# A graph network kernel: the order of work in its setup and between its layers, and who supplies half of the destination one-hots

## What was changed

- In layer 0 the destination one-hots of odd units alone are stored. In layer 2 they alone are loaded; for the even units VectorE compares anew (`destination_hot`) into the same buffer, and ScalarE widens either.
- In the setup the norm's constants are made in three lots in place of two, ahead of more of the sorting. The rests of the rows move from VectorE to GpSimd, and the sorting of block 0 stands no longer between them.
- Between layers 0 and 1 the rounded copies move from ScalarE to VectorE, the rests from GpSimd to VectorE, and TensorE waits for the rests unit by unit.
- Between layers 1 and 2 the first source and destination one-hots are made ahead of the parts of the table, one destination load is issued ahead in place of two, and the first loads of sources wait for the stored table rows.
- After each layer TensorE waits for the sums themselves, no more for VectorE's later signal; in layer 2 the groups are spread from the third unit on; two of the tail's row additions come before the last sums.

```diff
--- before.py
+++ after.py
...
@@ -459,8 +460,8 @@
         NV = len(UNITS_POST)
         CONSTS = 13
         CLEARED = 4
-        SOONER = 4
-        ROW_PARTS = (slice(0, SOONER * STEP), slice(SOONER * STEP, TILES))
+        ROW_LOTS = (0, 2, 4)
+        ROW_PARTS = (slice(0, 2 * STEP), slice(2 * STEP, 4 * STEP), slice(4 * STEP, TILES))
         MARGIN = 40
         APART = 7
         FB_ALL = GROUPS * WINDOWS
@@ -532,7 +533,8 @@
         part = lambda k: slice(k * F, (k + 1) * F)
         def place(layer, k):
 
-            return (k + 1) * NB[layer] * U // NG[layer] - 1
+            ahead = (0, 0, 2)[layer]
+            return ahead + (k + 1) * (NB[layer] * U - ahead) // NG[layer] - 1
 
         PLACES = [[place(layer, k) for k in range(NG[layer])] for layer in range(LAYERS)]
 
...
@@ -829,7 +835,7 @@
                     c = Count(sp, layer, b, first)
                     for u in range(U):
                         if layer == 0:
-                            if b < STORED:
+                            if b < STORED and u % 2:
                                 store_dst(b, u)
                             store_near(b, u)
                             if u == 2 and b < STORED:
@@ -848,7 +854,7 @@
                         if u >= 2 or not first:
                             sp.wait_ge(src_hot_ready, c.unit(u - 2, since=2))
                             load_unit(b, u)
-                        if b * U + u >= 3:
+                        if b * U + u >= 3 and u % 2 == 0:
                             load_dst(b * U + u - 1)
                         k = group_at(2, b * U + u + 1)
                         if k is not None:
@@ -862,6 +868,8 @@
                     sp.wait_ge(code_T_stored, 32 * STORED)
                     sp.wait_ge(edges_in, EDGE_LOADS + 32)
                     sp.wait_ge(near_widened, 2 * NB[1] * U)
+                    for k in range(2):
+                        sp.wait_ge(y_stored[k], 16 * len(range(k, NE[1], 2)))
                     for u in range(2):
                         load_unit(0, u)
 
...
@@ -898,8 +906,7 @@
                     for k in range(2):
                         sp.wait_ge(parts_stored[k], 16 * len(range(k, NE[1], 2)))
                     sp.wait_ge(unit_summed, U * (OFF[1] + NB[1]))
-                    for n in range(2):
-                        load_dst(n)
+                    load_dst(1)
                     sp.wait_ge(sums_ready, 2)
                     for e in EARLY[1]:
                         sp.dma_start(htab[:, in_unit(e.v), :], parts_tab[:, in_unit(e.v), :]).then_inc(parts_loaded, 16)
@@ -971,25 +978,15 @@
             nc.gpsimd.affine_select(out=below[:, :], in_=below[:, :], compare_op=ALU.is_gt, fill=0.0,
                                     base=0, pattern=[[1, P]], channel_multiplier=-1).then_inc(consts, 1)
 
-            def row_rest(v):
-                pool.wait_ge(first_part, v + 1)
-                nc.gpsimd.tensor_tensor(htab2[:, in_unit(v), 1, :], h_u[v], htab2[:, in_unit(v), 0, :].bitcast(fp32), ALU.subtract)\
-                    .then_inc(rest_made, 1)
-
             def clear_sums(layer):
 
                 for i, v in enumerate(ORDER[1] if layer == 1 else range(NV)):
                     own = tiles_of(v)
                     if layer == 1:
                         pool.wait_ge(sums_ready, 2)
-                    if layer == 0 and i >= 3:
-                        row_rest(i - 3)
                     pool.wait_ge(products_done, layer * NV + i + 1)
                     nc.gpsimd.memset(agg[:, own[0] * P:(own[-1] + 1) * P], 0.0).then_inc(sums_cleared, 1)
                 nc.gpsimd.memset(agg[:, TILES * P:], 0.0).then_inc(sums_cleared, 1)
-                if layer == 0:
-                    for v in range(NV - 3, NV):
-                        row_rest(v)
 
             def table_complete(layer):
                 if layer == 2:
@@ -1013,6 +1010,12 @@
                 for own, value in runs(values):
                     last = nc.gpsimd.memset(limits[:, k, own], float(value))
             last.then_inc(cleared, 1)
+
+            for i in range(STEPS):
+                for h in range(2):
+                    pool.wait_ge(h_ready[h], 2 * i + 2)
+                    nc.gpsimd.tensor_tensor(htab2[:, tiles(i, h), 1, :], hslot[i % ROW_SLOTS][h],
+                                            htab2[:, tiles(i, h), 0, :].bitcast(fp32), ALU.subtract).then_inc(rest_h[h], 1)
 
             def add_rows(z, v):
                 n = len(tiles_of(v))
@@ -1092,16 +1095,11 @@
                 act.wait_ge(code_T_stored, 32 * STORED)
                 for k in range(2):
                     act.wait_ge(near_stored[k], near_stores(k))
-                for v in range(NV + 1):
-                    if v < NV:
-                        act.wait_ge(rows_biased, v + 1)
-                        for j, t in enumerate(tiles_of(v)):
-                            last = nc.scalar.activation(h_u[v][:, j, :], h_u[v][:, j, :], ACT.Relu, scale=has[:, t:t + 1])
-                        last.then_inc(rows_scaled, 1)
-                    if v > 0:
-                        act.wait_ge(rows_scaled, v)
-                        nc.scalar.activation(htab2[:, in_unit(v - 1), 0, :], h_u[v - 1],
-                                             ACT.Copy).then_inc(first_part, 1)
+                for v in range(NV):
+                    act.wait_ge(rows_biased, v + 1)
+                    for j, t in enumerate(tiles_of(v)):
+                        last = nc.scalar.activation(h_u[v][:, j, :], h_u[v][:, j, :], ACT.Relu, scale=has[:, t:t + 1])
+                    last.then_inc(rows_scaled, 1)
 
             def standard_deviation(layer, i):
                 own = in_unit(ORDER[layer][i])
@@ -1258,10 +1256,10 @@
             make_std(0)
 
             for i in range(STEPS):
-                if i == 2:
-                    make_std(1)
-                if i in (0, SOONER):
-                    act.wait_ge(norm_ready, 1 if i == 0 else 2)
+                if i + 1 in ROW_LOTS[1:]:
+                    make_std(ROW_LOTS.index(i + 1))
+                if i in ROW_LOTS:
+                    act.wait_ge(norm_ready, ROW_LOTS.index(i) + 1)
                 own = hslot[i % ROW_SLOTS]
                 if i >= ROW_SLOTS:
                     act.wait_ge(rows_stored[i % ROW_SLOTS], 32 * (i // ROW_SLOTS))
@@ -1335,7 +1333,10 @@
                                 act.wait_ge(y_stored[k], 16 * len(range(k, NV, 2)))
                         if not (first and u < 2):
                             act.wait_ge(unit_summed, c.unit(u - 2))
-                        act.wait_ge(dst_loaded[u % 2], 16 * ((b * U + u) // 2 + 1))
+                        if u % 2:
+                            act.wait_ge(dst_loaded, 16 * ((b * U + u) // 2 + 1))
+                        else:
+                            act.wait_ge(dst_hot_ready, (b * U + u) // 2 + 1)
                         nc.scalar.activation(dst_wide[u % 2][:, 0:m, :], dst_slots[u % 2][:, 0:m, :], ACT.Copy)\
                             .then_inc(dst_wide_ready, 1)
                         act.wait_ge(unit_picked, c.unit(u, since=2))
@@ -1559,6 +1560,8 @@
                     if s == 0 and pair >= 2:
                         pe.wait_ge(block_added, OFF[1] + 2 * (pair - 1))
                     to = pair_ps[pair % 2]
+                    if pair == 0 and s < PAIR - 1:
+                        pe.wait_ge(rest_made, [v for v in range(NV) if PAIR_UNITS[s][-1] in tiles_of(v)][0] + 1)
                     if PAIR_UNITS[s][-1] >= TILES if n < PAIRED else s == U - 1:
                         pe.wait_ge(spills_copied, pair + 1)
                     if n < PAIRED and s == PAIR - 1:
...
@@ -1699,9 +1704,11 @@
                                 unit_turns(i, early_turn_ps, h_e[0]).then_inc(again, 1)
                                 pe.wait_ge(again, first + 15)
                                 unit_y(i, early_y_ps, turned[0]).then_inc(again, 1)
+                    pe.wait_ge(sums_ready, layer + 1)
 
                 weight = (w1, w2, wu)[layer]
-                pe.wait_ge(sums_ready, layer + 1)
+                pe.wait_ge(block_added, OFF[layer] + NB[layer])
+                pe.wait_ge(group_added, GOFF[layer] + NG[layer])
                 if layer == 2:
                     for i in range(NE[2], NV):
                         unit_products(2, i, post_ps[i - NE[2]]).then_inc(products_done, 1)
@@ -1771,13 +1778,6 @@
                 chained(lambda: V.reciprocal(rstd[0][:, own], std[:, own]))
                 V.scalar_tensor_tensor(out=nmr[0][:, own], in0=mean[:, own], scalar=-1.0, in1=rstd[0][:, own],
                                        op0=ALU.mult, op1=ALU.mult).then_inc(norm_ready, 1)
-
-            def rests(i, layer, value):
-
-                for h in range(2):
-                    dve.wait_ge(h_ready[h], i * 2 + (layer * 2 * STEPS + 2))
-                    V.tensor_tensor(htab2[:, tiles(i, h), 1, :], value[h], htab2[:, tiles(i, h), 0, :].bitcast(fp32), ALU.subtract)\
```

(107 more changed lines are left out.)

## The program it belongs to

```python
h = jnp.maximum(_layernorm(x), 0.0)
# first network, layer twice: W1 with a relu after it, then W2
msg = h[src] @ W.T + b
out = segment_sum(msg, dst) / jnp.maximum(cnt, 1.0)[:, None]
x = x + out
h = jnp.maximum(_layernorm(x), 0.0)
# second network
m = jax.nn.relu(concatenate([h[src], edge_emb_W[edge_type]], -1) @ msg_W.T + msg_b)
out = h + (segment_sum(m, dst) / jnp.clip(deg, 1.0)[:, None]) @ upd_W.T + upd_b
x = x + _layernorm_affine(out, ln_g, ln_b)
```

## The kernel as it stood

| | before |
|---|---|
| time, median of 3 | 1567.81 us |
| profiled execution, own time | 1568.69 us |
| its span | 1566.9 us |
| mean granted TensorE clock | 0.963 |
| PE / PEld busy | 1316.1 us (84%) / 1210.5 us (77%) |
| DVE busy | 1096.4 us (70%) |
| ACT busy | 1200.0 us (77%) |
| POOL busy | 1019.6 us (65%) |
| DMA moved | 320.98 MB, 205 GB/s |

### Profiler output for the unedited kernel

One profiled execution on the slowest core, in us unless ns is written; L12 is line 12 of the kernel. 1 busy time (PEld: TensorE's weight loads), 2 busy tenths in 40 slices (PEclk: granted clock), 3 DMA queues, 4 the chain that ended last, 5 costly groups with the idle time before them and its releaser, 6 DMA issues.

```text
span 1566.9 us, 35151 instructions
## 1 busy us (share of the span) xinstructions
PE 1316.1 (84%) x13033; PEld 1210.5 (77%) x13033; DVE 1096.4 (70%) x2405; ACT 1200.0 (77%) x1381; POOL 1019.6 (65%) x1015
## 2 busy tenths in 40 slices
PE   0488878888888898688999999669999999999993
PEld 0378868877887888467777777569999999899992
DVE  7799999999999998222445334456676777677775
ACT  6578888887798897857888788547677877778773
POOL 1447755667676752877777777367767767667761
PEclk9899999999999999899999999889999999999997
DMA  6355555555556423575556565669989998899982
GB/s 176 112 193 182 204 201 195 190 198 196 193 194 215 162 91 116 144 215 144 165 165 179 165 180 160 215 193 281 299 271 287 290 302 257 293 288 279 281 258 64
DMA packets 208680, 320.98 MB, mean 205 GB/s; under 512 B 31336, under 2 KB 151816, under 8 KB 208504
## 3 DMA queue, kind: packets, MB, share of 16 engines
q1 hardware_dynamic: 180856, 261.99, 51.3%
q0 software_dynamic: 27648, 56.68, 13.7%
HBM read 216.55 MB, written 102.00 MB: 203 GB/s over the span
## 4 chain that ended last, share of the span: by engine, by line
PE 27%; DVE 25%; issue 13%; POOL 10%; ACT 10%; DMA 10%; DVEq 4%; SPq 1%; ACTq 0%; POOLq 0%
PE banks L1375 27%; POOL rows_all L1008 10%; DVE region_b L1850 4%; DMA dst_slots<-dst_tab 4%; DMA rows_all<-table,src_all 4%; DVE dst_hot L1850 3%; ACT near_wide L1312 3%; DVE src_hot L1850 2%; DVE src_in_all L1850 1%; DVEq L2392 1%; DVE region_b L1882 1%; ACT dst_wide L1339 1%; ACT hslot L1073 1%; DVE hot L1850 1%; DMA region_b<-group_types 1%
## 5 line engine op out<-in xcount | busy, mean ns | idle before, releaser
L1008 POOL DMA_INDIRECT rows_all<-table,src_all x864 | 967.4, 1120 | 467.7 <-issue 263.2
L1292 ACT ACTIVATE near<-banks 128x1024 fp32r<-128x1024 f32 (+2 forms) x288 | 237.5, 856 | 88.2 <-PE banks L1375 85.8
L1312 ACT ACTIVATE near_wide<-near_in 128x1024 fp32r<-128x1024 uint8 (+1 forms) x288 | 238.6, 886 | 66.9 <-PE banks L1375 66.3
L1375 PE MATMUL banks<-near,htab 128*128 128x256 f32 x1764 | 280.6, 298 | 0.0
L1339 ACT ACTIVATE dst_wide<-dst_slots 128x1792 fp32r<-128x1792 bf16 (+1 forms) x120 | 190.6, 1588 | 93.7 <-DMA dst_slots<-dst_tab 86.9
L1375 PE MATMUL banks<-near_wide,htab 128*128 128x512 f32 x882 | 230.5, 412 | 10.1 <-ACT near_wide L1312 10.0
L1375 PEld LDWEIGHTS banks<-near,htab 128*128 128x128 f32 x1764 | 232.2, 194 | 3.7
L1297 ACT ACTIVATE near_bytes<-near 128x1792 uint8<-128x1792 f32 (+1 forms) x144 | 229.2, 1591 | 4.6
L1375 PE MATMUL banks<-hot,rows_all 128*128 128x128 f32 x1728 | 216.0, 279 | 12.3 <-DMA rows_all<-table,src_all 12.3
L1375 PEld LDWEIGHTS banks<-hot,rows_all 128*128 128x128 f32 x1728 | 208.5, 196 | 16.2 <-issue 14.5
L1375 PE MATMUL banks<-type_rows,region_b 128*128 128x128 bf16 x1132 | 199.8, 221 | 9.4 <-DVE region_b L2316 9.4
(11 more groups left out here) (235 smaller groups left out, 1903.5 us busy)
## 6 DMA issues: line engine op xcount, KB each, us to landing
dst_slots<-dst_tab SPq DMA_DIRECT2D x60, 448.0 KB
dst_slots<-dst_tab SPq DMA_DIRECT2D x60, 384.0 KB
near_in<-near_tab SPq DMA_DIRECT2D x108, 192.0 KB, 2.7
dst_tab<-dst_hot SPq DMA_DIRECT2D x40, 448.0 KB
near_tab<-near_bytes SPq DMA_DIRECT2D x72, 224.0 KB
dst_tab<-dst_hot SPq DMA_DIRECT2D x40, 384.0 KB
rows_all<-table,src_all POOLq DMA_INDIRECT x864
near_tab<-near_bytes SPq DMA_DIRECT2D x72, 192.0 KB
```

Source lines behind the costliest of these rows:

```text
L1008: nc.gpsimd.indirect_dma_start(out=to[:, c, :], out_offset=None, in_=tab[layer], in_offset=bass.IndirectOffsetOnAxis(ap=cols[:, c:c + 1], ...
L1292: nc.scalar.activation(near[slot][:, at:at + own, :], near_ps[h][:, 0:own, :], ACT.Copy)\
L1312: nc.scalar.activation(wide_piece(n, h), near_slot(n)[:, :, at:at + size, :].rearrange("p b j f -> p j b f"), ACT.Copy).then_inc(near_wide ...
L1375: return nc.tensor.matmul(to, left, right, start=start, stop=stop)
```

## On the chip

Run time went down by 0.9%.

The changed kernel took 1556.18 us (median of 10 runs, 1546.61 to 1561.58) beside 1569.18 us of the kernel before (10 runs, 1562.46 to 1575.32). The ratio is 0.991, with a 95% interval from 0.9888 to 0.9931: faster by 0.9%, 13 us in the medians. Forecast were 1545 us, that is 23 us less; the gain came at a little over half of its size. The profiled execution spans 1553.8 us beside 1566.9 us.

A forecast was written before the change was run, and what follows sets the result against it. The prediction took a different limit in each stage (VectorE in layer 0, TensorE in layer 2) and summed by stage: 6 + 2 + 6 + 3 + 1 + 5 = 23 us, so 1545 us, with 8 chances in 10 for 1530 to 1561.

The forecast's parts named there:

- the 23 us of the sum: Whole kernel: gains of 6 (setup), 2 (layer 0), 6 (first seam), 3 (second seam), 1 (tail) and 5 us (layer 2).
- the 10 us for the seams and the tail: Between layers and at the end: 6 us at the first seam, 3 at the second, 1 in the tail.
- the 2 us for layer 0: Layer 0, VectorE busy 185.16 of 200 us: its work stays, half of the stores go, 2 us gained.
- the 11 us for the setup and layer 2: Setup, first unit 6 us sooner; layer 2, 5 us net from fewer destination loads against 60 added compares.
- The setup: forecast 6 us: Setup: 14 rests of 0.56 us, about 8 us, leave VectorE for idle GpSimd; first unit 6 us sooner.
- The forecast's other half: Setup: moving the rests off VectorE also lets ScalarE start earlier; no size of its own.
- The first seam: forecast 6 us: Between layers 0 and 1: ScalarE's rounded copies, 5.6 us, leave the chain before layer 1's gathers; 6 us with handovers.
- The second seam and the tail: forecast 3 and 1 us as guesses: Between layers 1 and 2, with TensorE's earlier waits, 3 us; at the kernel's end 1 us.
- Layer 2: forecast 5 us net from the halving: Layer 2: TensorE's idle time bounds the gain at some 19 us; against it 60 compares of about 1.0 us.
- The strongest way to the other side: Layer 2 and first seam: a third of 60 us of compares reaches TensorE, first units delayed 10 us; 1575 us.

## Afterwards

### Why the prediction came out right in direction and too large in size

1545 us were forecast and 1556.18 us measured; the range of 1530 to 1561 us holds it. Of the 23 us of the sum, the 10 us for the seams and the tail came true to 8 or 9 us and the 2 us for layer 0 to 1 us; the 11 us for the setup and layer 2 did not come. **The main cause of the 0.9% is the order of work at the seams**, the first above all: ScalarE's copies no longer stand between the relus ahead of the table's last store, and the gathers of layer 1 start sooner. With the seams and the setup changed and all destination one-hots stored and loaded as before, the kernel ran at 0.9913 of the time of the kernel before, and with the halving as well at 0.991: the whole gain is there without the halving. With the first seam alone put back as it was, the kernel took 1562.98 us, ratio 0.9945: 5.5 us of the 13 us were lost. In the traces the second seam gives 2.3 us and the tail 1.2 us. What is left of the 13 us, some 4 us, lies in small leads of layers 0 and 2, less a loss in layer 1, each about as large as what it varies by among the traces of kernels that are alike there; it was not isolated.

**The setup: forecast 6 us, measured none.** The failing step was "GpSimd did nothing between 22 and 50 us, so it can take the rests" (14 subtractions). An idle engine was taken for a free one. While GpSimd subtracts, certain instructions of VectorE do not finish. The kernel before, VectorE's timeline:

```profile
27.08 0.21 DVE L1830 TENSOR_SCALAR first_tile<-base_all 128x104 int32<-128x104 int32 x1
...
29.90 0.32 DVE L1833 TENSOR_TENSOR rows_all<-dst_all,base_all 128x160 f32<-128x160 int32 x1
...
37.81 0.42 DVE L1876 TENSOR_TENSOR region_b<-region_b 128x512 f16<-128x512 f16 x1
...
43.77 0.19 DVE L1958 SCALAR_TENSOR_TENSOR region_a<-rank,region_a 128x32 f32<-128x32 f32 x1
```

The kernel after, where the line numbers are the same but for 14.22 and 19.09, one instruction with and without company:

```profile
14.22 0.18 DVE L1763 TENSOR_TENSOR mean<-stats 128x14 f32<-128x14 f32 x1
...
19.09 0.98 DVE L1763 TENSOR_TENSOR mean<-stats 128x14 f32<-128x14 f32 x1
...
33.81 1.16 DVE L1830 TENSOR_SCALAR first_tile<-base_all 128x104 int32<-128x104 int32 x1
...
35.26 1.01 DVE L1833 TENSOR_TENSOR rows_all<-dst_all,base_all 128x160 f32<-128x160 int32 x1
...
40.91 1.49 DVE L1876 TENSOR_TENSOR region_b<-region_b 128x512 f16<-128x512 f16 x1
...
46.35 0.86 DVE L1958 SCALAR_TENSOR_TENSOR region_a<-rank,region_a 128x32 f32<-128x32 f32 x1
```

and GpSimd's subtractions in the same stretch:

```profile
18.77 1.27 POOL L1017 TENSOR_TENSOR htab<-hslot,htab 128x512 fp32r<-128x512 f32 x1 [10.31 <-ACT htab L1089]
...
33.39 1.52 POOL L1017 TENSOR_TENSOR htab<-hslot,htab 128x512 fp32r<-128x512 f32 x1 [2.66 <-ACT htab L1089]
35.09 0.99 POOL L1017 TENSOR_TENSOR htab<-hslot,htab 128x384 fp32r<-128x384 f32 x1 [0.19 <-ACT htab L1089]
40.51 2.74 POOL L1017 TENSOR_TENSOR htab<-hslot,htab 128x512 fp32r<-128x512 f32 x2 [4.42 <-ACT htab L1089]
...
46.12 1.04 POOL L1017 TENSOR_TENSOR htab<-hslot,htab 128x384 fp32r<-128x384 f32 x1 [0.45 <-ACT htab L1089]
```

The instruction at 19.09 us ends at 20.07, as the subtraction of 18.77 us does at 20.04; at 14.22 us, with GpSimd idle, the same one took 0.18 us. L1830 went from 0.21 to 1.16 us, L1833 from 0.32 to 1.01, L1876 from 0.42 to 1.49, L1958 from 0.19 to 0.86. Eleven instructions grew so, by 8.8 us together; the 14 rests that left VectorE had taken 8.7 us. One sum paid the other, and the first destination one-hot came at 60.8 us in place of 60.5. The forecast's other half, that ScalarE starts earlier, came true and did not last: its first row came at 16.4 us in place of 22.4, its last at 48.9 in place of 49.1, with 4.1 us of waits for VectorE's norm constants on the way (1.2 before). With the subtractions left out it came at 54.5 us and the whole was 9 us faster; with them back on VectorE it came at 58.6 us and the whole was no slower. The Trainium skill, in "SBUF — State Buffer", section "Who interferes with whom", says that VectorE and GpSimd share one pair of ports, that a VectorE instruction with two SBUF inputs contends with a GpSimd instruction that reads SBUF, and that the second to come waits until the first is through. By that rule an instruction that is held can't end before the subtraction does, and ends behind it by no more than its own length. The trace agrees: 20.07 us follows 20.04 us, and each of the eleven ends 0.03 to 0.85 us behind the end of a subtraction, which is less than it takes alone. L1830 reads one input and grew all the same; that sentence does not cover it.

**Layer 0: forecast 2 us.** The last of layer 0's count matrices came 3.0 us sooner in the changed kernel's trace, but from 0.3 us later to 1.3 us sooner than before in four other kernels with the same setup. On average over these five it is 1.2 us. The reason given, that half of the stores go, is not borne out: with all of them kept the lead was 1.3 us too.

**The first seam: forecast 6 us, right.** 4.7 us in the pair of traces, 5.5 us when undone. The named mechanism, ScalarE's copies between the relus in front of the table's last store, is the one that ran: its first and last relu start 14.6 us apart in place of 19.6 us. The rests, which left GpSimd there, brought next to nothing: from the landing of the last store to the first gather it is 1.44 us before and after.

**The second seam and the tail: forecast 3 and 1 us as guesses, measured 2.3 and 1.2 us.** 1.85 us of the former lie between the last addition of layer 1's sums and VectorE's first instruction on the products, where TensorE now waits for the sums directly. Its products also ran at a granted clock of 1.00 there and of 0.52 before, which was not separated from it.

**Layer 2: forecast 5 us net from the halving, measured nothing.** The balance was right in kind, but its terms were not sized: the gain was only bounded, at 19 us, and the compares had no price of their own. Half of the stores and loads, with the compares left out, are worth about 12 us (1545.48 us, ratio 0.9832 beside 0.9913 with all of them), and the 60 compares cost those 12 us again. A net of a few us either way is not excluded, as each ratio is known to some 4 us. The failing step is the one that counted the compares only as time in VectorE's own queue. They reach into GpSimd's: the timeline of the changed kernel shows gathers, of which most take 0.94 us,

```profile
1238.54 1.04 POOL L1005 DMA_INDIRECT rows_all<-table,src_all  x1 [0.30 <-issue]
1239.89 1.49 POOL L1005 DMA_INDIRECT rows_all<-table,src_all  x1 [0.30 <-issue]
1241.69 0.94 POOL L1005 DMA_INDIRECT rows_all<-table,src_all  x1 [0.30 <-issue]
```

and on VectorE in that moment one compare:

```profile
1239.62 0.95 DVE L1850 TENSOR_TENSOR dst_slots<-columns_b,slot_dst 128x1536 bf16<-128x1536 bf16 x1
```

The gather at 1239.89 us takes 1.49 us, and the next starts 1.80 us behind it, where 1.25 us is usual. Of the 301 gathers that start between 1080 and 1510 us, the 75 that overlap a compare take 1.22 us on average and the 226 others 0.97 us, 19 us in all. And the gathers had just come to matter. The chain of waits from 1080 to 1510 us before (shares by line),

```profile
by line: PE banks L1375 27.2%; POOL rows_all L1008 18.5%; DMA dst_slots<-dst_tab 13.3%; issue 10.2%; DMA rows_all<-table,src_all 8.3%; ACT dst_wide L1339 4.8%; DMA region_b<-group_types 4.0%; DVE rows_all L2479 1.8%; DVE message_rest L2446 
```

had TensorE first, then the gathers and the destination loads; after,

```profile
by line: POOL rows_all L1005 47.6%; issue 19.2%; PE banks L1376 10.0%; DMA rows_all<-table,src_all 6.2%; DMA dst_slots<-dst_tab 2.4%; POOL region_b L1022 1.9%; DVE rows_all L2482 1.8%; DVE message_rest L2447 1.6%; DMA region_b<-group_types 
```

the gathers hold 47.6%, at an "issue" of 19.2% that is mostly the 0.30 us from the end of a gather to the next. So the change lifted the limit that it had aimed at (the destination loads, 13.3% to 2.4%) and lengthened the next one by about as much. How the 12 us are shared between slower gathers and VectorE's fuller queue (348 of 430 us busy, 305 before) was not separated. The new place of layer 2's first group was worth nothing: with it put back the kernel took 1557.85 us, ratio 0.9915.

**The strongest way to the other side** had a third of the 60 us of compares reaching TensorE and 10 us lost at the first seam, for 1575 us. About a fifth of the compares' time did reach the end; the copies and rests of the seam cost nothing there, since TensorE's first sums of layer 1 started at 635.1 us, 10 us sooner than before, while VectorE was still making the later rows (to 646 us).

What stays open: why layer 1 took 347.9 us from its first gather to its last sum and 345.2 us before. In kernels that are the same there it took between 343.8 and 350.5 us.

### What to carry to other kernels

Before work is moved from VectorE to GpSimd because GpSimd is idle, look at what VectorE runs in those moments: here 14 subtractions of 1.0 to 1.7 us on GpSimd lengthened eleven of VectorE's instructions by 8.8 us, as much as they had saved it (8.7 us). The same holds in the other direction for compares on VectorE beside gathers that GpSimd issues (985 ns each without the compares, 1035 ns with them). At a seam between layers, find the engine whose chain ends in the store that the next stage waits for, and take everything off it that the store does not need; here the copies held 5.6 us of that chain, and 5.5 us of the time hung on them. When a stage has two limits that lie close together, price what the relief of one does to the other.

### What the runs showed of the hardware

- A GpSimd instruction of 1.0 to 1.3 us can hold a VectorE instruction of 0.2 us until it ends: 0.18 us alone, 0.98 us beside a subtraction. The batch-norm statistics, with one input, did not grow: 21 of them took 4.15 us beside the subtractions at 24.11 and 25.82 us, and 4.15 us in the kernel without subtractions.
- GpSimd need not read for that: beside its zeroing of 6272 elements in each partition (8.40 us, 5.31 us long) a VectorE instruction on 576 integers that began at 9.28 us took 4.74 us (0.46 us before).
- An indirect DMA of one gather keeps GpSimd busy for 0.94 us in most cases, and for 1.22 us on average where it overlaps a compare of two inputs in SBUF on VectorE (75 gathers; 0.97 us for the 226 others), so compares slow gathers without touching their data.
